# Four graph layers on one core: loops written out, second layer's products ordered by source tile over four banks, and unread TensorE products around two norms

### What does this kernel compute?

```python
h = jnp.maximum(_layernorm(x), 0.0); x = x + _L0_gnn_ref(adj, h, ...)   # maximum over 25 neighbours, linear, relu
h = jnp.maximum(_layernorm(x), 0.0); x = x + _L1_gnn_ref(h, adj, W, a)
h = jnp.maximum(_layernorm(x), 0.0); x = x + _L2_gnn_ref(h, adj, ...)
h = jnp.maximum(_layernorm(x), 0.0); x = x + _L3_gnn_ref(h, adj, W, a)  # eight heads of the form of _L1

def _L1_gnn_ref(h, adj, W, a):
    Wh = jnp.einsum('bnd,fd->bnf', h, W)
    e = (Wh @ a[:F_, 0])[:, :, None] + (Wh @ a[F_:, 0])[:, None, :]
    e = jnp.where(e > 0, e, ALPHA * e)
    attention = jax.nn.softmax(jnp.where(adj > 0, e, NEG_INF), axis=-1)
    return jnp.einsum('bij,bjf->bif', attention, Wh)

def _L2_gnn_ref(feature, graph, W_w, W_b, Q_w, Q_b, K_w, K_b):
    h = jnp.einsum('bnd,ed->bne', feature, W_w) + W_b
    q = jnp.einsum('bnd,ed->bne', h, Q_w) + Q_b
    k = jnp.einsum('bnd,ed->bne', h, K_w) + K_b
    e = jnp.einsum('bnd,bmd->bnm', q, k) / SCALE
    e = jnp.where(e >= 0, e, NEG_SLOPE * e)
    a = jax.nn.softmax(jnp.where(graph == 0, -1e9, e), axis=2)
    return jax.nn.relu(jnp.einsum('bnm,bmd->bnd', a, h))
```

### What does the change do?

All engines' loops over graphs are written out. In the second layer, target tiles 0 to 3 are accumulated side by side in four PSUM banks, source tile by source tile, as the masks come; tiles 4 to 7 follow, each into its bank. ScalarE scales and copies one half of a bank, VectorE adds the other from PSUM. The features of graph b+1 are transposed between the two halves of the third layer's norm, into other banks. `keep_warm` issues products of 128x512 f16 that nothing reads: 20, 12 (20 for the last graph) and 3 around the transposes of the third layer's norm, 18 and 3 around those of the fourth's.

```diff
@@ -150,7 +150,7 @@
         big_dst = sb("big_dst", [P, T, HEADS])
         neg_dst = sb("neg_dst", [P, T])
         beta = sb("beta", [P, T, HEADS])
-        o1 = sb("o1", [P, 2, 2 * (C + 1)])
+        o1 = sb("o1", [P, HALF, C + 1])
 
         chosen = o1[:, :, :].rearrange("p a w -> p (a w)").bitcast(F16)[:, 0:N].rearrange("p (t o) -> p t o", t=T)
         ww_turned = o1[:, 0, 0:C]
...
@@ -186,7 +186,9 @@
         rank_ps = ps_n[:, 0:T + 1]
         listed_ps = ps_n[:, 32:32 + OVER]
         chosen_ps = ps_n[:, :].bitcast(F16)
-        turn_banks = [(ps_n[:, :], ps_n[:, :]), (ps_n[:, :], ps_m[:, :]), (ps_a[:, 0, :], ps_a[:, 1, :])]
+        turn_banks = [(ps_n[:, :], ps_n[:, :]), (ps_a[:, 0, :], ps_a[:, 1, :]), (ps_a[:, 0, :], ps_a[:, 1, :])]
+        FIRST_BANKS, NEXT_BANKS = (ps_n[:, :], ps_m[:, :]), (ps_e[:, 2, :], ps_e[:, 3, :])
+        out1_banks = [ps_a[:, 0, :], ps_a[:, 1, :], ps_m[:, :], ps_n[:, :]]
         wh_banks = [(0, 3, ps_a[:, 0, :]), (3, 6, ps_a[:, 1, :]), (6, 8, ps_m[:, :])]
 
 
...
@@ -635,17 +634,16 @@
                     turn_mask(b, j)
                 ramps(b, 0, 0, range(COMPARED, T))
                 if has_next:
-                    next_turn_features(b + 1)
-                    far_row(b + 1, 1 - parity, HALF)
+                    for t in range(HALF, T):
+                        far_row(b + 1, 1 - parity, t)
+                W = C + 1
                 for t in range(T):
                     act.wait_ge(out1_done, b * T + t + 1)
-                    if t >= 2:
-
-                        act.wait_ge(x2_ready, b * T + t - 1)
-                    act.activation(o1[:, t % 2, :], ps_a[:, t % 2, 0:2 * (C + 1)], ACT.Copy)\
-                        .then_inc(o1_ready, 1)
-                    if has_next and t in (0, 2, 4):
-                        far_row(b + 1, 1 - parity, HALF + 1 + t // 2)
+                    if t >= HALF:
+
+                        act.wait_ge(x2_ready, b * T + t - HALF + 1)
+                    act.activation(o1[:, t % HALF, :], out1_banks[t % HALF][:, W:2 * W], ACT.Copy,
+                                   scale=beta[:, t, 0:1]).then_inc(o1_ready, 1)
                     if t == 5:
                         layer_deviation(b, 1, 0)
                     if t == 6:
...
@@ -655,6 +653,8 @@
                 turn(b, 1, 0)
                 layer_norm(b, 1, 1)
                 turn(b, 1, 1)
+                if has_next:
+                    next_turn_features(b + 1, NEXT_BANKS)
                 act.wait_ge(qk_done, b * 2 + 1)
                 act.activation(q_t, wide_e[0], ACT.Identity, bias=cols[:, 3:4], scale=SLOPE * SCORE_SCALE)\
                     .then_inc(qk_ready, 1)
...
@@ -753,9 +753,8 @@
                 turn(0, 0, f)
             act.wait_ge(act_own, own.value)
             act.sem_clear(act_own)
-            with act.Fori(0, B - 3, 2) as even:
-                for parity in range(2):
-                    attention(even + parity, parity, True, True)
+            for b in range(B - 2):
+                attention(b, b % 2, True, True)
             attention(B - 2, 0, True, False)
             attention(B - 1, 1, False, False)
 
...
@@ -765,14 +764,11 @@
             def rows(t):
                 return slice(t * P, t * P + P)
 
-            def next_turn_features(nb, first):
-                if not first:
-
-                    pe.wait_ge(v_ready, (nb - 1) * GROUP_COUNT + 1)
+            def next_turn_features(nb, banks):
                 for f in range(2):
                     pe.wait_ge(h0_ready, nb * T + HALF * (f + 1))
                     for t in range(HALF):
-                        last = pe.transpose((ps_n, ps_m)[f][:, rows(t)], h0[:, HALF * f + t, :], ident[:, :])
+                        last = pe.transpose(banks[f][:, rows(t)], h0[:, HALF * f + t, :], ident[:, :])
                     last.then_inc(h0_turned, 1)
 
             def rank(nb):
...
@@ -833,6 +829,12 @@
                 pe.matmul(o, nothing[0:1, :], identb[0:1, :].unsqueeze(1).broadcast_to([1, 512 // P, P]),
                           start=True, stop=False)
 
+            def keep_warm(n, bank):
+
+                for _ in range(n):
+                    pe.matmul(bank, identh[:, :], before[:, :].unsqueeze(1).broadcast_to([P, 512 // P, P]),
+                              start=True, stop=True)
+
             def turn(b, layer, f):
                 pe.wait_ge(h_ready, b * 3 * T + T * layer + HALF * (f + 1))
                 if layer == 0 and f:
...
@@ -896,28 +898,45 @@
                 spread_max(b, 0)
                 for j in range(2, T):
                     turn_mask(b, parity, j)
+                W = C + 1
+
+                def product(t, part, j, k, start, stop):
+                    return pe.matmul(out1_banks[t % HALF][:, part * W:part * W + W], pos[:, part, j, rows(t)],
+                                     vp[0][:, j, 0, k, part * W:part * W + W], start=start, stop=stop)
+
+                pe.wait_ge(v_ready, b * GROUP_COUNT + 1)
+                for bank in out1_banks:
+                    clear(bank)
+                pe.wait_ge(parts_done, b * GROUP_COUNT + 1)
+                for j in range(T):
+                    pe.wait_ge(pos_ready, b * T * (1 + HEADS) + j + 1)
+                    for t in range(HALF):
+                        for part in range(2):
+                            for k in range(3):
+                                last = product(t, part, j, k, False, j == T - 1 and part == 1 and k == 2)
+                        if j == T - 1:
+                            last.then_inc(out1_done, 1)
+                for t in range(HALF, T):
+
+                    pe.wait_ge(x2_ready, b * T + t - HALF + 1)
+                    for part in range(2):
+                        for n in range(3 * T):
+                            last = product(t, part, n // 3, n % 3, n == 0, n == 3 * T - 1)
+                    last.then_inc(out1_done, 1)
+
+                keep_warm(20, ps_e[:, 0, :])
+                pe.wait_ge(x2_ready, b * T + HALF + 1)
+                turn(b, 1, 0)
                 if has_next:
-                    next_turn_features(b + 1, False)
-                pe.wait_ge(parts_done, b * GROUP_COUNT + 1)
-                W = C + 1
-                for t in range(T):
-                    if t >= 2:
-                        pe.wait_ge(o1_ready, b * T + t - 1)
-
-                    for part in range(2):
-                        o = ps_a[:, t % 2, part * W:part * W + W]
-                        for n in range(3 * T):
-                            j, k = n // 3, n % 3
-                            if t == 0 and part == 0 and k == 0:
-                                pe.wait_ge(pos_ready, b * T * (1 + HEADS) + j + 1)
-                            last = pe.matmul(o, pos[:, part, j, rows(t)], vp[0][:, j, 0, k, part * W:part * W + W],
-                                             start=(n == 0), stop=(n == 3 * T - 1))
-                    last.then_inc(out1_done, 1)
-
-                for f in range(2):
-                    turn(b, 1, f)
+                    next_turn_features(b + 1, NEXT_BANKS)
+                keep_warm(12 if has_next else 20, ps_e[:, 0, :])
+                turn(b, 1, 1)
+                keep_warm(3, ps_e[:, 0, :])
                 pe.wait_ge(h_t_ready, b * 6 + 4)
                 wide(wide_e[0], qk_w[:, 0, :], h_t).then_inc(qk_done, 1)
+                if has_next:
+
+                    pe.wait_ge(h0_t_ready, (b + 1) * 2 + 2)
                 wide(wide_e[1], qk_w[:, 1, :], h_t).then_inc(qk_done, 1)
                 pe.wait_ge(qk_ready, b * 2 + 2)
                 for t in range(T + 2):
...
@@ -952,9 +971,6 @@
                         pe.wait_ge(probs_t_ready, b * T + u + 1)
                         if u:
                             pe.wait_ge(x3_ready, b * T + u)
-                        elif has_next:
-
-                            pe.wait_ge(h0_t_ready, (b + 1) * 2 + 2)
                         for j in range(T):
                             last = pe.matmul(ps_m[:, 0:C], p_t[u % 2][:, rows(j)], hp[:, j, :],
                                              start=(j == 0), stop=(j == T - 1))
...
@@ -962,8 +978,10 @@
                     if has_next and t == 5:
                         turn_chosen(b + 1)
 
-                for f in range(2):
-                    turn(b, 2, f)
+                turn(b, 2, 0)
+                keep_warm(18, ps_e[:, 3, :])
+                turn(b, 2, 1)
+                keep_warm(3, ps_e[:, 3, :])
                 project(b, 1)
                 spread_source(b, 1, 0)
                 if has_next:
...
@@ -1348,9 +1365,8 @@
                 if t == 0:
 
                     dve.wait_ge(stored, ZERO_ROWS + b * 16)
-                o, tot = o1[:, t % 2, :], o1_tot[:, t % 2, :]
-                dve.scalar_tensor_tensor(out=tot, in0=o[:, W:2 * W], scalar=beta[:, t, 0:1], in1=o[:, 0:W],
-                                         op0=ALU.mult, op1=ALU.add).then_inc(v_att, ch.one())
+                tot = o1_tot[:, t % 2, :]
```

(33 more changed lines are left out.)

### What does the profiler show before the change?

The page is one execution under the profiler, slowest core; times in us unless marked ns, Lnnn a source line. Parts: engine busy times, 40 slices in busy tenths (PEclk is TensorE's granted clock), DMA queues, the critical chain, the costliest instruction groups (busy, mean ns, idle before and its releaser), DMA issues.

```text
span 1889.9 us, 35459 instructions
## 1 busy us (share of the span) xinstructions
PE 1339.8 (71%) x12995; PEld 1030.5 (55%) x12995; DVE 1376.1 (73%) x4078; ACT 1192.3 (63%) x1609; POOL 997.7 (53%) x961
## 2 busy tenths in 40 slices
PE   0002578797869687796869687796969787877875
PEld 0001465576547566575547566575547565666654
DVE  5622487888779787879769777888769874983476
ACT  2200437885669647875669646975669645983686
POOL 2777747466575547566675457556665557300000
PEclk9999989898889789997889799997989799897988
DMA  4624234213251235114251235114251124000000
GB/s 155 162 51 52 48 88 71 71 36 104 48 108 33 49 86 98 45 32 106 51 105 32 48 87 109 35 30 116 43 104 35 38 47 52 20 13 1 1 1 12
DMA packets 73912, 114.56 MB, mean 61 GB/s; under 512 B 16723, under 2 KB 50646, under 8 KB 73686
## 3 DMA queue, kind: packets, MB, share of 16 engines
q0 software_dynamic: 29696, 60.88, 19.1%
q1 hardware_dynamic: 43990, 50.95, 8.4%
HBM read 103.37 MB, written 8.39 MB: 59 GB/s over the span
## 4 chain that ended last, share of the span: by engine, by line
PE 42%; DVE 23%; ACT 18%; issue 10%; POOL 4%; DMA 0%; SPq 0%; DVEq 0%; POOLq 0%; ACTq 0%; another core or an unknown queue 0%
PE ps_a L996 7%; PE ps_e L848 6%; ACT pos L606 6%; PE ps_m L959 4%; PE ps_e L929 4%; POOL gathered L430 4%; PE ps_m L984 4%; ACT vp_sb L592 3%; PE ps_a L913 3%; DVE best_in L1104 3%; DVE gathered L1207 3%; PE ps_a L948 3%; ACT h L533 3%; PE ps_a L859 2%; ACT pos L666 1%
## 5 line engine op out<-in xcount | busy, mean ns | idle before, releaser
L430 POOL DMA_INDIRECT gathered<-feature_table,idx x832 | 870.5, 1046 | 516.8 <-issue 248.1
L606 ACT ACTIVATE pos<-ps_e,big_dst 128x1024 bf16<-128x1024 f32 x552 | 566.0, 1225 | 30.2 <-PE ps_e L848 17.4
L1320 DVE TENSOR_TENSOR pos<-pos,mask_t 128x1024 bf16<-128x1024 bf16 x512 | 325.1, 688 | 9.8 <-ACT pos L606 9.5
L913 PE MATMUL ps_a<-vp_sb,pos 128*128 128x129 bf16 x3072 | 209.5, 233 | 64.0 <-DVE pos L1341 45.1
L913 PEld LDWEIGHTS ps_a<-vp_sb,pos 128*128 128x128 bf16 x3072 | 193.3, 104 | 81.8 <-DVE pos L1341 60.9
L996 PEld LDWEIGHTS ps_a<-vp_sb,pos 128*128 128x128 bf16 x4096 | 214.7, 104 | 30.4 <-DVE pos L1320 17.3
L996 PE MATMUL ps_a<-vp_sb,pos 128*128 128x102 bf16 x4096 | 229.6, 220 | 0.0
L424 POOL TENSOR_TENSOR all_out<-all_out,recip 128x1024 f32<-128x1024 f32 x8 | 15.4, 1928 | 341.1 <-DVE recip L1418 341.1
L1207 DVE TENSOR_TENSOR gathered<-gathered 128x128 f32<-128x128 f32 (+2 forms) x256 | 128.1, 521 | 56.8 <-DMA gathered<-feature_table,idx 52.4
L1367 DVE CUSTOM_DVE_ANT_0 pos<-ps_e,pos 128x1024 f32<-128x1024 f32 x64 | 78.2, 1222 | 94.3 <-ACT pos L673 89.4
L848 PE MATMUL ps_e<-h_t,src_bc 128*128 128x512 f32 x288 | 140.7, 611 | 0.0
(11 more groups left out here) (175 smaller groups left out, 2339.6 us busy)
## 6 DMA issues: line engine op xcount, KB each, us to landing
adj_sb<-in_adj SPq DMA_DIRECT2D x32, 1024.0 KB, 10.6
gathered<-feature_table,idx POOLq DMA_INDIRECT x832
xin<-in_x SPq DMA_DIRECT2D x8, 512.0 KB, 5.5
x<-in_x SPq DMA_DIRECT2D x8, 512.0 KB, 4.2
feature_table<-h SPq DMA_DIRECT2D x8, 512.0 KB, 6.0
out_x<-xres SPq DMA_DIRECT2D x8, 512.0 KB
over_rows<-feature_table,over_idx POOLq DMA_INDIRECT x96
w_sb<-in_w SPq DMA_DIRECT2D x1, 128.0 KB
```

The lines of the kernel that those rows point to most:

```text
L430: pool.indirect_dma_start(out=out, out_offset=None, in_=tables[parity], in_offset=bass.IndirectOffsetOnAxis(ap=index, axis=0)).then_inc(do ...
L606: act.activation(pos[:, head % 2, j, :], wide_e[head % 2 if g else 1], ACT.Relu, bias=big_dst[:, j, head:head + 1], scale=STEEP).then_inc( ...
L913: last = pe.matmul(o, pos[:, part, j, rows(t)], vp[0][:, j, 0, k, part * W:part * W + W], start=(n == 0), stop=(n == 3 * T - 1))
L1320: dve.tensor_tensor(here, here, mask_t[:, j, :], ALU.min).then_inc(pos_ready, 1)
```

### How long did it take before?

| | |
|---|---|
| time, median of 3 (range) | 1893.32 us (1891.84 to 1895.41) |
| profiled execution: time / span | 1892.08 / 1889.9 us |
| busy: TensorE, VectorE, ScalarE, GpSimd | 71%, 73%, 63%, 53% |
| chain that ended last: TensorE, VectorE, ScalarE, issue | 42%, 23%, 18%, 10% |
| granted clock, mean of the span | 0.899 |
| granted clock at 692.4 to 698.0 / 754.0 to 762.0 us | 0.69 / 0.79 |
| granted clock at 706 to 740 / 762 to 860 us | 1.00 / 0.91 |

### What was expected?

It took VectorE, not TensorE, as the second layer's bound, with most gain following the norms. The terms 0.4 + 1.7 + 2.0 + 0.6 = 4.7 us per graph, 38 us for eight, gave 1856 us, range 1836 to 1880.

### What happened to the run time?

Change in run time: -2.5%.

The changed kernel takes 1845.23 us (median; 1844.24 to 1852.4), the kernel before 1892.58 us beside it: ratio 0.9754, 95% interval 0.9736 to 0.9771, some 47 us less. The forecast was 1856 us in a range of 1836 to 1880. Three of the four runs of the changed kernel had a mean granted clock of 0.934 or 0.935; the one of 1852.4 us had 0.886 and was not profiled.

The account below looks back on a forecast made before the run.

Parts of the forecast that it names:

- VectorE bounds the second layer, so the new order is worth 0.4 us per graph: Second layer, first to eighth combine: VectorE has no gap, only 1.40 us idle before can be touched; 0.4 us counted.
- the unread products should nearly fit into the gaps: Norms' transposes: TensorE sat idle 5.48 us before the second transposes, the first filler is spent before the norm is ready.
- Query/key and transposes give 1.7 us per graph: After the third layer's norm: filled gaps hold the clock up, 2.2 us, of which about 1.7 gets through.
- its own work letting only 1.7 of 2.2 us through: Transposes and query/key products: they give 2.2 us, of which VectorE's own work lets about 1.7 through.
- Transposes and projection of the other norm give 2.0 us per graph: Fourth layer's norm chain: filled gaps hold the clock up for transposes and projection, 2.0 us per graph.
- Writing out the loops gives 0.6 us per graph: Loops over graphs: removes a 1.87 us issue gap at a loop boundary and shorter ones around it, 0.6 us per graph.
- The last layer may be granted less: Last layer: about 12 us of filler work per graph lowers its clock from 0.91 to about 0.84, losing some 6 us.
- the way to 1903 us: Strongest other side: last layer loses some 6 us per graph, kernel takes about 1903 us; 0.08 given for slower.

### Why was the prediction right, and where its terms were off?

**The main cause.** The change makes the kernel 2.5% faster (ratio 0.9754, 0.9736 to 0.9771), 47 us, and the largest single cause, close to half of that, is the products that nobody reads. They fill TensorE's gap in the norms ahead of the third and fourth layers, and the granted clock in the query/key products goes from 0.74 to 1.00 (5.39 to 3.70 us for the same work), in the projection from 0.73 to 1.00 (the stretch 6.00 to 4.41 us). Without the unread products, all else kept, the kernel took 1866.11 us instead of 1845.23, with clocks of 0.77 and 0.74 there; the kernel before with unread products alone took 0.9902 of its time. The profiled spans of the changed kernel without and with them are 1864.7 and 1843.3 us. Between these two, query/key give 18.8 us over eight graphs, the projection 14.5 and the transposes ahead of both 4.6. Given back are 10.5 us in the last layer's heads, 3.1 in the last graph's norm, 1.9 ahead of the first masked maximum and 1.2 ahead of the first combine. The Trainium skill, "TensorE: Matmul & The Clock Gate", section "What's actually happening", says that the throttled clock is the default and activity releases it. The changed kernel with and without its unread products agrees, as the two differ only in that activity.

The other half is the second layer's new order and banks (from the first product to the eighth combine 13.7 us less, 7.9 of them in the last graph) and the written-out loops (7.3 us by stretches, 3.7 by the medians of a kernel with them alone). With only the order of the first four tiles undone, 11.1 of the 13.7 us are lost again. The rest goes with the four banks and the shorter combine. What the moved feature transposes give by themselves was not tried.

**VectorE bounds the second layer, so the new order is worth 0.4 us per graph: right in its mechanism for seven graphs, missed the eighth.** The forecast held that VectorE sets the pace from the first combine to the eighth, whatever TensorE gains. In graph 2 TensorE's products took 25.2 us instead of 32.0, and first to eighth combine went only from 21.15 to 20.66 us. Over graphs 0 to 6, the way from first product to eighth combine shrank by 5.8 us together, 0.8 per graph. But the last graph has no searches on VectorE; there the combines came as fast as TensorE delivered, and they went from 19.8 to 12.5 us. With the order of the first four tiles undone the kernel took 1855.73 us (by the profiled spans 7.6 us more than the changed kernel), and its last graph took 6.6 us longer from first to eighth combine. The forecast multiplied one graph by eight. The forecast also held that the unread products should nearly fit into the gaps. In the last graph they did not: its 40 outlast the third layer's norm (9.75 us from the eighth combine to the query/key products, 6.66 before): 3.1 us lost.

**Query/key and transposes give 1.7 us per graph: right for graph 2, too small for the eight.** Measured over all: 2.3 us for query/key to first score product, 0.5 for the late transposes ahead of it in each graph but the last, less 0.2 given back before the first masked maximum. VectorE is still on the next graph's sums when its input is ready, which the forecast had as its own work letting only 1.7 of 2.2 us through. The step that failed was to price from graph 2 alone: its stretch took 6.60 us before, the shortest of the eight, and the others up to 7.95 (57.7 us together, 7.2 each). After the change all eight take 4.90.

**Transposes and projection of the other norm give 2.0 us per graph: right.** 13.5 us over eight graphs for the projection and 3.9 for the stretch that ends with the late transposes, 2.2 per graph.

**Writing out the loops gives 0.6 us per graph: near.** By stretches it is 6.3 us at two back edges and 1.0 us in the looped graphs, 7.3 in all, 0.9 per graph. With the loops alone written out, the time fell to 0.9981 (0.9963 to 0.9998), which is 0.4 to 7 us. The gain is mostly at the two boundaries inside the loop, 2.8 and 3.5 us from the last result to the next graph's first compare, and not in a general cost of looped code. The Trainium skill, "Advanced Engine Details and Errata", section "Control Flow Timing", has 108 ns for a compare-and-branch; the boundary here held TensorE for 1.87 us without issue, so what was to be had was far more than that.

**The last layer may be granted less: real, and smaller than feared.** The forecast had it as the way to 1903 us, with 6 us per graph at a clock of 0.84. The last layer's heads did grow, by 8.2 us over eight graphs: in graphs 3 to 5 from 75.8-77.1 to 78.6 us, at 0.92 instead of 0.95, and in the last graph from 67.3 to 70.0. The three kernels without unread products (the one before, the changed one without them, loops alone) have 601.4, 599.1 and 604.3 us there, those with them 607.3 to 613.6. Each figure is from one profile, and the kernel with the loops alone also had 70.0 in the last graph, so the cost goes with the unread products but the last graph's share is not proof. It belonged in the sum as a term of about 1 us per graph. Which of the two groups of unread products causes it was not tried.

**The sum.** The forecast was 4.7 us per graph, 38 in all; between the two profiled spans it is 46.6 us: first product to query/key products 14.2 (forecast 3, for the combines alone), query/key to the first masked maximum 16.7, third layer 3.9, projection 13.5, written-out loops 7.3, last layer's heads -8.2, start and rest -0.8. The terms that were too small (last graph, query/key) outweighed the one that was left out (the last layer), so the forecast came out 11 us high. That it missed by no more is in part luck, as the errors have opposite signs.

### What carries over to other kernels?

Where TensorE waits several microseconds for a norm and a dense stretch on the critical path follows, read the granted clock of that stretch; if it is well under 1.00, try unread products that end before the awaited result. Here they brought 0.74 to 1.00. Fit their number to each gap, the last iteration's too. Price a repeated stage from all its repetitions: first, typical and last differ, and an engine that is bound by side work in all iterations can be free in the last. Look afterwards for what the extra activity costs later on.

### What did the runs show of the hardware?

The clock can fall with TensorE at work. In graph 3's last layer of the changed kernel, windows of 4 us:

```profile
980.00:984.00 4.00, 3.06 (x18) 1.64 (x15) 3.90 (x8) 4.00 (x5) 2.51 (x3) 1.00 0.10 28
984.00:988.00 4.00, 4.00 (x29) 2.87 (x28) 4.00 (x8) 4.00 (x5) 3.08 (x4) 1.00 0.13 38
988.00:992.00 4.00, 4.00 (x55) 4.00 (x52) 3.93 (x13) 3.97 (x6) 3.09 (x4) 0.57 0.18 49
992.00:996.00 4.00, 4.00 (x43) 2.90 (x40) 2.96 (x5) 0.39 (x2) 3.08 (x4) 1.00 0.25 55
```

TensorE is busy 4.00 of 4.00 us at a clock of 1.00, then granted 0.57 (mostly the 1.2 GHz level), then 1.00 again (2.4 GHz). The work ahead of the fall is sparse in records, 29 in 4 us: the first layer's small f32 products, behind an idle 0.94 us. Read in stretches of 0.5 us, and leaving out the start of the heads and the kernel's last microsecond, the changed kernel has 14 such falls over its eight last layers, the kernel before 6 and the changed kernel without unread products 4. In graphs 3 to 5 of the changed kernel, where the heads take 78.6 us each, two of the three falls per graph begin right behind such small products. In the kernel before, a fall begins there in graphs 1, 2 and 4 and none in graphs 0, 3, 5 and 6, so these products alone do not decide it. What sets the falls off stays open.

A dense stretch does not start at the full clock. The changed kernel's second-layer products of graph 3 begin at 839.3 us after sparse mask transposes:

```profile
831.00:839.00 8.00, 3.86 (x20) 1.96 (x20) 7.06 (x5) 7.53 (x6) 6.78 (x5) 0.51 0.58 165
839.00:845.00 6.00, 5.71 (x55) 5.71 (x56) 5.32 (x9) 4.45 (x5) 4.78 (x5) 0.52 0.18 46
845.00:852.00 7.00, 7.00 (x127) 7.00 (x124) 5.87 (x11) 4.85 (x6) 4.38 (x6) 1.00 0.58 170
```

55 products in 6 us at 0.52, then 127 in 7 us at 1.00. The stretch from first product to first combine varies with this between graphs: 11.8 us in graph 4, where the first 2.7 us run at 0.50, and 13.4 in graph 6, where the first 6.0 do. No gap ahead of it was filled here.
